# A centring matrix in place of a mean matrix, squares on ScalarE, masks ahead of scores, and new instruction lists, in an eight-core attention and feed-forward kernel

## The chip, the cores and the metric

The kernel runs on all 8 cores of one Trainium2 chip, one program on each core with its own data and no exchange between cores. The metric is the device time in microseconds of the slowest core.

## What is computed

The input is 4 sequences of 1024 tokens of width 128. First comes one causal attention with a residual and a layernorm, then six layers that each hold a windowed attention (16 heads of 64, window 32, rotary tables, l2-normed q and k) and a gated feed-forward part, then a last residual and layernorm:

```python
for i in range(DEPTH):                                   # 6
    x = attn_layer(shift_tokens(x), Wqkv[i], q_scale[i], k_scale[i], Wo[i]) + x
    x = ffn_layer(shift_tokens(x), ln_g[i], ln_b[i], W1[i], b1[i], W2[i], b2[i]) + x

def ffn_layer(x, g, bln, W1, b1, W2, b2):
    mu = x.mean(-1, keepdims=True)
    var = ((x - mu) ** 2).mean(-1, keepdims=True)
    xn = (x - mu) / jnp.sqrt(var + 1e-05) * g + bln
    hg = xn @ W1 + b1
    a, gate = jnp.split(hg, 2, -1)
    return a * jax.nn.gelu(gate, approximate=False) @ W2 + b2
```

The change touches the layernorm at the head of the feed-forward part (`mu`, `x - mu`, the squares) and the order of all the rest.

## The kernel before, in words

Two cores share a sequence. Each core works on 640 tokens, 5 tiles of 128, so six layers make 30 tiles T = 0 to 29 (`ALL`). Stage 1 (the first attention) is written out ahead of them. After that the kernel is a software pipeline: every engine has one list of steps, each step a small function of a tile T or of a feed-forward chunk f, and it runs its list strictly in order. Steps wait for one another through counting semaphores. The lists are written out by hand for the first and last tiles and as a loop of `at_tile`, `at_chunk` and `at_weights` calls for those between (`at_tile` acts for 3 <= T < 25).

The steps of one tile:

- `fetch` (ScalarE L925, L926, VectorE L1212, L1213) splits the input tile into `xs_hi` and `xs_lo`. `project_k`, `project_q` and `values` (TensorE, L646 to L648) multiply them with the split weights, each 512 columns wide, three matmuls to a bank.
- `square_k` and `square_q` (ScalarE L952, L957), `sum_k`, `sum_q`, `floor_k` and `floor_q` (VectorE L1264 to L1277) and `norm_k`, `norm_q` (GpSimd L471, L476, a power of -0.5) make the l2 norms. `rotate_*` (VectorE L1232, L1236), `add_k`, `add_q` (GpSimd L480, L484), `scale_k` (VectorE L1282) and `scale_q` (GpSimd L489) make k and q. `split_weights` (GpSimd L338) works on the next layer's weights in between.
- `turn_q`, `turn_k`, `turn_p` and `turn_o` (TensorE L625) transpose. ScalarE copies the results out (`copy_*`, L935, L975, L981).
- `scores(T, j)` fills bank 4 + j: a bf16 matmul with the mask (L682), then 16 small ones (L686) that add to it. It waits for the bank and for the copies of q and k, and only then issues the mask. `top` (VectorE L1287) takes maxima, `lower` (TensorE L697) subtracts them, `exps` (ScalarE L1000) makes the probabilities.
- `weigh` (TensorE L707) multiplies with the values. `total`, `inverse` and `share` (VectorE L1298 to L1309) normalise, `outputs` (TensorE L716) projects, `add_x` (VectorE L1314) adds the residual. The banks 4 and 5 that `weigh` fills are free for the masks of the next tile when `share` is done.

The steps of one feed-forward chunk f (per layer two of 256 columns and one of 128, so 18 in all, of which the first two tiles make the first, the next two the second, the last one the third):

- `shift` (VectorE L1320, L1321) copies with a shift into `ysh`. `mean` (TensorE L724) puts the mean in PSUM, `centre` (VectorE L1327) subtracts it and writes `xc`, `squares` (GpSimd L494) squares `xc`, `variance` (TensorE L730) sums over partitions, `add_eps` (VectorE L1332), `deviation` (GpSimd L500, the power), `diagonal` (VectorE L1338), `spread` (TensorE L737) and `normed` (VectorE L1346) scale. All use PSUM bank 4 (`LN_BANK`), which is also a bank of scores and of `weigh`, so `mean(f)` waits until `exps(T, 0)` has read it, and the next `weigh` waits for `normed(f)`.
- `gain` (ScalarE), `low_part` (VectorE L1351), `up(f, j)` for three j (TensorE L750 to L752), `gates` (ScalarE L1017, Gelu, behind a table load), `hidden` (VectorE L1356), `down` (TensorE L761), `add_y` (VectorE L1363).

GpSimd's list in the middle reads `add_k, add_q, norm_k, squares, deviation, norm_q, scale_q` for each tile, with a chunk where one is due.

## Time and profile before

| what | value |
|---|---|
| three timed runs | 622.13, 622.94, 622.73 us; median 622.73 |
| the profiled execution's own time | 622.78 us |
| its span, slowest core (core 0) | 621.0 us |
| spans of the 8 cores | 617.1 to 621.0 us |
| mean granted TensorE clock of core 0 | 0.975 |
| one layer in the middle, from one `add_y` to the same a layer on | 90.4 us |

The span is the time from the first to the last instruction of the slowest core. The device time holds some 1.8 us around it. All rows shown are of core 0.

### The profile page before, as it was taken

Reading aid. Unit: us, or ns where it says so; the run is one execution under the profiler, and the core shown is the slowest. Engines: PE = TensorE matmul, PEld = TensorE weight load, DVE = VectorE, ACT = ScalarE, POOL = GpSimd, SP = SyncE. Lnnn points to the kernel's source line nnn. Section 1 sums busy time; section 2 is a strip of 40 time slices with the busy share of each in tenths; the row PEclk is TensorE's granted clock in tenths of the full one; section 3 lists DMA queues with packets and bytes.
Section 4 is the critical chain, followed back from the end, with each engine's and each line's share of the span. In section 5 each row is a group of like instructions: output and inputs, shape, how many; then the busy total and the mean of one; then the engine's idle time right before and its main releaser. Section 6 shows DMA issues by size and latency. Waiting matters only on the chain.

```text
span 621.0 us, 17685 instructions; the slowest of 8 cores (617.1 to 621.0 us)
## 1 busy us (share of the span) xinstructions
PE 568.1 (91%) x6675; PEld 468.6 (75%) x6675; DVE 506.8 (82%) x872; ACT 413.5 (67%) x696; POOL 467.4 (75%) x234
## 2 busy tenths in 40 slices
PE   5955899999999999999999999999999989999984
PEld 2654678878788888788787888788887768787873
DVE  0757799899898899898798998798988888998454
ACT  3612576877777768677858678767687847676741
POOL 7446898887788877888876988877898787777411
PEclk9967999999999999999999999999999999999996
DMA  8320434334333354433344343243333213223200
GB/s 230 97 86 13 107 88 104 91 89 132 89 92 91 80 117 104 102 94 93 81 114 119 93 103 78 73 123 109 89 98 82 52 40 74 79 69 82 70 2 21
DMA packets 34590, 55.09 MB, mean 89 GB/s; under 512 B 9806, under 2 KB 14156, under 8 KB 34508
## 3 DMA queue, kind: packets, MB, share of 16 engines
q1 hardware_dynamic: 31258, 50.45, 32.2%
q10 hardware_dynamic: 3250, 3.52, 2.0%
q8 instruction: 55, 0.90, 0.7%
q14 instruction: 27, 0.22, 0.1%
HBM read 22.14 MB, written 0.33 MB: 36 GB/s over the span
## 4 chain that ended last, share of the span: by engine, by line
PE 45%; POOL 24%; DVE 15%; issue 11%; ACT 3%; DMA 1%; SPq 0%; DVEq 0%; POOLq 0%; ACTq 0%
PE ps L625 10%; POOL rn L476 7%; POOL rn L471 7%; PE ps L686 6%; POOL t L489 5%; PE ps L716 4%; PE ps L646 3%; PE ps L761 3%; DVE t L1236 3%; PE ps L707 3%; PE ps L648 3%; PE ps L647 3%; DVE t L1232 2%; DVE ss L1264 2%; PE ps L750 2%
## 5 line engine op out<-in xcount | busy, mean ns | idle before, releaser
L471 POOL TENSOR_TENSOR rn<-ss,half 128x16 f32<-128x16 f32 x30 | 87.3, 2910 | 19.3 <-DVE ss L1273 17.9
L476 POOL TENSOR_TENSOR rn<-ss,half 128x16 f32<-128x16 f32 x30 | 87.1, 2904 | 13.7 <-DVE ss L1277 13.7
L1232 DVE TENSOR_TENSOR t<-ps,rot 128x1024 f32<-128x1024 f32 x60 | 73.1, 1219 | 17.9 <-ACT sq L952 13.6
L480 POOL TENSOR_TENSOR t<-t 128x1024 f32<-128x1024 f32 x30 | 73.0, 2433 | 12.8 <-DVE t L1236 12.7
L484 POOL TENSOR_TENSOR t<-t 128x1024 f32<-128x1024 f32 x30 | 71.1, 2371 | 13.2 <-DVE t L1236 13.0
L1236 DVE TENSOR_TENSOR t<-ps,rot 128x512 f32<-128x512 f32 x120 | 76.6, 680 | 0.0
L625 PE MATMUL ps<-ident,t 128*128 128x128 f32 x480 | 66.1, 278 | 6.9 <-POOL t L489 5.9
L975 ACT COPY kpad<-ps 64x512 f32<-64x512 f32 x120 | 69.7, 580 | 3.8 <-PE ps L625 1.5
L625 PEld LDWEIGHTS ps<-ident,t 128*128 128x128 f32 x480 | 54.6, 142 | 19.0 <-POOL t L489 10.2
L686 PE MATMUL ps<-kpad,qT 128*32 128x128 f32 x1920 | 64.9, 276 | 0.0
L646 PE MATMUL ps<-wqk_lo,xs_hi 128*128 128x512 f32 x120 | 55.2, 460 | 10.0 <-DVE xs_lo L1213 10.0
L686 PEld LDWEIGHTS ps<-kpad,qT 128*32 128x32 f32 x1920 | 48.8, 110 | 16.4 <-issue 16.4
L489 POOL TENSOR_TENSOR t<-t,rn 128x1024 f32<-128x1024 f32 x30 | 57.1, 1904 | 4.5 <-POOL rn L476 0.4
L707 PE MATMUL ps<-vbd,pT 128*32 128x128 f32 x1920 | 58.6, 274 | 1.8 <-DVE ysh L1346 1.7
L707 PEld LDWEIGHTS ps<-vbd,pT 128*32 128x32 f32 x1920 | 50.9, 110 | 12.1 <-issue 10.7
L716 PEld LDWEIGHTS ps<-oT,wo 128*128 128x128 f32 x480 | 57.9, 192 | 1.3 <-issue 0.6
L716 PE MATMUL ps<-oT,wo 128*128 128x128 f32 x480 | 58.6, 276 | 0.2 <-ACT oT L935 0.2
L935 ACT COPY pT<-ps 128x512 f32<-128x512 f32 x60 | 32.6, 589 | 33.3 <-PE ps L625 33.1
L935 ACT COPY oT<-ps 128x512 f32<-128x512 f32 x60 | 32.5, 589 | 32.2 <-PE ps L625 32.2
L1000 ACT ACTIVATE prob<-ps 128x512 f32<-128x512 f32 x60 | 35.7, 598 | 24.0 <-PE ps L697 23.7
L1287 DVE TENSOR_REDUCE nmax<-ps 128x8 fp32r<-128x512 f32 x60 | 41.2, 686 | 10.0 <-PE ps L686 9.2
L648 PE MATMUL ps<-wqk_hi,xs_hi 128*128 128x512 f32 x120 | 49.0, 409 | 0.0
(133 smaller groups left out, 1428.9 us busy)
## 6 DMA issues: line engine op xcount, KB each, us to landing
vbd<-vsb SPq DMA_DIRECT2D x480, 64.0 KB, 2.0
raw<-in_wqkv SPq DMA_DIRECT2D x18, 512.0 KB, 3.8
rot<-in_rot SPq DMA_DIRECT2D x6, 640.0 KB, 5.2
wo<-in_wo ACTq DMA_DIRECT2D x5, 512.0 KB, 3.5
raw<-in_w SPq DMA_DIRECT2D x6, 341.0 KB, 3.2
qk_sc<-in_qk_sc SPq DMA_DIRECT2D x6, 128.0 KB, 5.6
w<-in_w ACTq DMA_DIRECT2D x5, 128.0 KB
t<-in_xT SPq DMA_DIRECT2D x1, 512.0 KB, 3.2
```

The source lines that it names most:

```text
L471: nc.gpsimd.tensor_tensor(rn[:, T % 2, 1, :], ss[:, T % 2, 1, :], half[:, :], ALU.pow).then_inc(k_norm, 1)
L476: nc.gpsimd.tensor_tensor(rn[:, T % 2, 0, :], ss[:, T % 2, 0, :], half[:, :], ALU.pow).then_inc(q_norm, 1)
L480: nc.gpsimd.tensor_tensor(t1[:, 1, :], t1[:, 1, :], t2[:, 1, :], ALU.add).then_inc(k_added, 1)
L484: nc.gpsimd.tensor_tensor(t1[:, 0, :], t1[:, 0, :], t2[:, 0, :], ALU.add).then_inc(q_added, 1)
L489: nc.gpsimd.tensor_tensor(by_head(t1[:, 0, :]), by_head(t1[:, 0, :]), per_head(rn[:, T % 2, 0, :]), ALU.mult).then_inc(q_ready, 1)
L625: mm = nc.tensor.transpose(ps[:, bank, m * P:(m + 1) * P], src[:, o:o + P], ident[:, :])
L646: nc.tensor.matmul(ps[:, bank, :], xs_hi[:, T % 2, :], lo, start=True, stop=False)
L686: mm = nc.tensor.matmul(ps[w * WIN:(w + 1) * WIN, 4 + j, (m % 4) * P:(m % 4 + 1) * P], qT[:, T % 2, m, w * WIN:(w + 1) * WIN], kpad[:, m, ...
L707: mm = nc.tensor.matmul(ps[w * WIN:(w + 1) * WIN, 4 + m // 4, (m % 4) * P:(m % 4 + 1) * P], pT[:, m, w * WIN:(w + 1) * WIN], vbd[:, T % 2, ...
L716: mm = nc.tensor.matmul(ps[:, 1, 0:P], wo[:, m, :], oT[:, m, :], start=(m == 0), stop=(m == PAIRS - 1))
L1232: nc.vector.tensor_tensor(by_head(t1[:, g, :]), src, cos, ALU.mult).then_inc(done, 1)
L1236: nc.vector.tensor_tensor(by_head(t2[:, g, :])[:, :, e:e + DH // 2], src[:, :, DH // 2 - e:DH - e], sin, ALU.mult).then_inc(done, 1)
```

## The change

TensorE multiplies the shifted input with a centring matrix (identity less 1/128), so PSUM holds the difference from the mean at once. ScalarE squares it from PSUM and copies it to `xc`. VectorE's `centre` and GpSimd's `squares` are gone. Variance and the spread reciprocal go to the other half of the bank, columns 256 on, since the difference is still to be read. `variance` now waits for both of ScalarE's steps. The two masks of a tile are a step of their own, which waits for the banks alone. The tiles that the loops cover stay the same, but the first three and the last five tiles and the end of stage 1 are written out anew, and the loops have another order.

```diff
@@ GpSimd
-                def squares(f):
-                    w = chunk_cols(f)[1]
-                    pool.wait_ge(xc_ready, f + 1)
-                    nc.gpsimd.tensor_tensor(sqc[:, 0:w], xc[:, 0:w], xc[:, 0:w], ALU.mult).then_inc(sqc_ready, 1)
@@ TensorE
+                def masks(T):
+
+                    mask = maskw[:, 0:512] if T % TILES == 0 else maskw[:, 512:1024]
+                    for j in range(2):
+                        take(pe, 4 + j, (exp_done, 2 * T + j + 1))
+                        nc.tensor.matmul(ps[:, 4 + j, :], identb[:, :], mask, start=True, stop=True)
+
                 def scores(T, j):
...
-                    take(pe, 4 + j, (exp_done, 2 * T + j + 1))
...
-                    nc.tensor.matmul(ps[:, 4 + j, :], identb[:, :], mask, start=True, stop=True)
...
-                def mean(f):
+                def centre(f):
...
-                    nc.tensor.matmul(ps[:, LN_BANK, 0:cols], mean_w[:, :], ysh[:, 0:cols], start=True, stop=True).then_inc(mean_done, 1)
+                    nc.tensor.matmul(ps[:, LN_BANK, 0:cols], centre_w[:, :], ysh[:, 0:cols], start=True, stop=True).then_inc(centred, 1)
 
                 def variance(f):
 
+                    pe.wait_ge(xc_ready, f + 1)
                     pe.wait_ge(sqc_ready, f + 1)
@@ ScalarE
+                def squares(f):
+                    cols = chunk_cols(f)[1]
+                    act.wait_ge(centred, f + 1)
+                    nc.scalar.activation(sqc[:, 0:cols], ps[:, LN_BANK, 0:cols], ACT.Square).then_inc(sqc_ready, 1)
+
+                def keep_centred(f):
+                    cols = chunk_cols(f)[1]
+                    act.wait_ge(centred, f + 1)
+                    after(act, xr_ready, f)
+                    nc.scalar.copy(xc[:, 0:cols], ps[:, LN_BANK, 0:cols]).then_inc(xc_ready, 1)
@@ VectorE
-                def centre(f):
-                    cols = chunk_cols(f)[1]
-                    dve.wait_ge(mean_done, f + 1)
-                    dve.wait_ge(ysh_ready, 2 * f + 2)
-                    nc.vector.tensor_tensor(xc[:, 0:cols], ysh[:, 0:cols], ps[:, LN_BANK, 0:cols], ALU.subtract).then_inc(xc_ready, 1)
...
                 def normed(f):
                     cols = chunk_cols(f)[1]
+                    dve.wait_ge(xc_ready, f + 1)
                     dve.wait_ge(rb_done, f + 1)
```

The start of the new lists, GpSimd's and TensorE's:

```diff
+                keep(TILES - 3); keep_next(TILES - 2); keep_next(TILES - 1); add_k(0); add_q(0)
+                norm_k(0); norm_q(0); scale_q(0); split_weights(1, K_PIECE); norm_k(1)
...
+                last_probs(); last_values(); turn_x(2); turn_x(3); project_k(0)
+                turn_x(4); project_q(0, 0); values(0, 0); project_q(0, 1); values(0, 1)
+                project_k(1); masks(0); turn_k(0, 0); turn_k(0, 1); project_q(1, 0)
```

Three places of the new order follow. **First, TensorE at the scores of tile 14**, from `weigh(13)` on, the kernel before and then the change. L707 and L698 are `weigh`, L625 and L612 transposes (source `t` is q, `on` the attention output), L682 and L666 the masks, L686 and L677 the scores, L697 and L688 `lower`, L716 and L707 the outputs.

```order
L707 MATMUL ps<-vbd,pT 32x128 x32
L625 MATMUL ps<-ident,t 128x128 x8
L682 MATMUL ps<-maskw,identb 128x512
L686 MATMUL ps<-kpad,qT 32x128 x16
L625 MATMUL ps<-ident,on 128x128 x8
L682 MATMUL ps<-maskw,identb 128x512
L686 MATMUL ps<-kpad,qT 32x128 x16
L697 MATMUL ps<-nmax,identr 128x512
L716 MATMUL ps<-oT,wo 128x128 x8
```

```order
L698 MATMUL ps<-vbd,pT 32x128 x32
L612 MATMUL ps<-ident,t 128x128 x8
L666 MATMUL ps<-maskw,identb 128x512 x2
L612 MATMUL ps<-ident,on 128x128 x8
L677 MATMUL ps<-kpad,qT 32x128 x32
L688 MATMUL ps<-nmax,identr 128x512
L707 MATMUL ps<-oT,wo 128x128 x8
```

Both masks now stand ahead of `turn_o`, and both halves of the scores follow one another behind it.

**Second, TensorE at the mean of chunk 7**, some rows further on. L724 is `mean`, L715 `centre`, L730 and L722 `variance`, and the rows with `wqk` are `project_k(16)`.

```order
L648 MATMUL ps<-wv_hi,xs_hi 128x512
L724 MATMUL ps<-ysh,mean_w 128x256
L697 MATMUL ps<-nmax,identr 128x512
L646 MATMUL ps<-wqk_lo,xs_hi 128x512
L647 MATMUL ps<-wqk_hi,xs_lo 128x512
L648 MATMUL ps<-wqk_hi,xs_hi 128x512
L646 MATMUL ps<-wqk_lo,xs_hi 128x512
L647 MATMUL ps<-wqk_hi,xs_lo 128x512
L648 MATMUL ps<-wqk_hi,xs_hi 128x512
L730 MATMUL ps<-mean_c,sqc 128x1 x2
L625 MATMUL ps<-ident,prob 128x128 x8
```

```order
L633 MATMUL ps<-wv_lo,xs_hi 128x512
L634 MATMUL ps<-wv_hi,xs_lo 128x512
L635 MATMUL ps<-wv_hi,xs_hi 128x512
L715 MATMUL ps<-ysh,centre_w 128x256
L633 MATMUL ps<-wv_lo,xs_hi 128x512
L634 MATMUL ps<-wv_hi,xs_lo 128x512
L635 MATMUL ps<-wv_hi,xs_hi 128x512
L688 MATMUL ps<-nmax,identr 128x512
L722 MATMUL ps<-mean_c,sqc 128x1 x2
L633 MATMUL ps<-wqk_lo,xs_hi 128x512
L634 MATMUL ps<-wqk_hi,xs_lo 128x512
```

The matmul with the centring matrix has moved ahead of the second half of `values(15)`, and `variance` ahead of `project_k(16)` instead of behind it.

**Third, GpSimd at the same chunk.** L471 and L468 are `norm_k`, L494 the squares, L500 and L492 `deviation`, L476 and L473 `norm_q`, L489 and L486 `scale_q`.

```order
L471 TENSOR_TENSOR rn<-ss,half 128x16
L494 TENSOR_TENSOR sqc<-xc 128x256
L500 TENSOR_TENSOR rstd<-var,half 128x2
L476 TENSOR_TENSOR rn<-ss,half 128x16
L489 TENSOR_TENSOR t<-t,rn 128x1024
```

```order
L481 TENSOR_TENSOR t<-t 128x1024
L468 TENSOR_TENSOR rn<-ss,half 128x16
L492 TENSOR_TENSOR rstd<-var,half 128x2
L473 TENSOR_TENSOR rn<-ss,half 128x16
L486 TENSOR_TENSOR t<-t,rn 128x1024
```

The squares are gone from between `norm_k` and `deviation`.

On ScalarE `squares` and `keep_centred` stand behind `exps(T, 0)` and ahead of `copy_v(T + 1, 0)` and `exps(T, 1)`. On VectorE `add_x`, `shift` and `add_y` now stand ahead of `top(T, 1)`. The transfers on SyncE's queue keep their order.

## Rows read from the trace of the kernel before

**Rows 1.** The page, busy time by engine, and the granted TensorE clock in 40 slices.
```profile
PE 568.1 (91%) x6675; PEld 468.6 (75%) x6675; DVE 506.8 (82%) x872; ACT 413.5 (67%) x696; POOL 467.4 (75%) x234
...
PEclk9967999999999999999999999999999999999996
```

**Rows 2.** Busy time of each engine in one layer in the middle (table by stretches).
```profile
303.40:393.80 90.40, 87.41 (x1089) 73.64 (x1089) 79.93 (x134) 66.98 (x112) 74.62 (x36) 1.00 0.38 98
```

**Rows 3.** Waits of TensorE and its weight loads in that layer: us, times, longest.
```profile
PE ps L625 <- POOL t L489: 1.4, 3, 0.7
PE ps L682 <- DVE on L1309: 0.8, 2, 0.4
PE ps L646 <- DVE xs_lo L1213: 0.5, 2, 0.3
PE ps L707 <- DVE ysh L1346: 0.3, 1, 0.3
...
PEld ps L686 <- issue: 2.7, 10, 0.3
```

**Rows 4.** TensorE in order of time, tiles 14 and 15: start, duration, idle before.
```profile
311.96 1.09 PE L625 MATMUL ps<-ident,t 128*128 128x128 f32 x8
313.46 0.38 PE L682 MATMUL ps<-maskw,identb 128*128 128x512 bf16 x1 [0.40 <-DVE on L1309]
...
319.05 0.48 PE L646 MATMUL ps<-wv_lo,xs_hi 128*128 128x512 f32 x1
...
319.82 0.39 PE L646 MATMUL ps<-wv_lo,xs_hi 128*128 128x512 f32 x1
...
320.52 0.59 PE L724 MATMUL ps<-ysh,mean_w 128*128 128x256 f32 x2
...
329.15 1.09 PE L625 MATMUL ps<-ident,t 128*128 128x128 f32 x8 [0.23 <-POOL t L489]
```

**Rows 5.** GpSimd in order of time over the same chunk.
```profile
318.26 2.91 POOL L471 TENSOR_TENSOR rn<-ss,half 128x16 f32<-128x16 f32 x1
321.65 0.61 POOL L494 TENSOR_TENSOR sqc<-xc 128x256 f32<-128x256 f32 x1 [0.48 <-DVE xc L1327]
323.50 0.69 POOL L500 TENSOR_TENSOR rstd<-var,half 128x2 f32<-128x2 f32 x1 [1.23 <-DVE var L1332]
324.16 2.90 POOL L476 TENSOR_TENSOR rn<-ss,half 128x16 f32<-128x16 f32 x1
```

**Rows 6.** VectorE in order of time, from the residual to the shift of chunk 7.
```profile
319.33 0.29 DVE L1314 TENSOR_TENSOR yT<-ps,xT 128x128 f32<-128x128 f32 x1
...
319.97 0.29 DVE L1321 COPY ysh<-yT 64x256 f32<-64x256 f32 x1
```

**Rows 7.** Groups by line and shape, ScalarE: a read of 256 columns from PSUM.
```profile
L1017 ACT ACTIVATE gl<-ps,vec 128x256 f32<-128x256 f32 x24 | 11.4, 480 | 0.2
```

**Rows 8.** First tiles: TensorE at `project_k(1)` and `turn_q(3)`, GpSimd at `scale_q(1)` and `scale_q(2)`.
```profile
58.17 0.79 PE L646 MATMUL ps<-wqk_lo,xs_hi 128*128 128x512 f32 x1 [6.46 <-DVE xs_lo L1213]
...
112.43 1.09 PE L625 MATMUL ps<-ident,t 128*128 128x128 f32 x8 [0.48 <-POOL t L489]
...
77.66 1.91 POOL L489 TENSOR_TENSOR t<-t,rn 128x1024 f32<-128x1024 f32 x1
...
92.58 1.90 POOL L489 TENSOR_TENSOR t<-t,rn 128x1024 f32<-128x1024 f32 x1
```

**Rows 9.** Last tiles: GpSimd's `add_k(25)`, VectorE's `shift(13)`, TensorE at `mean(13)`, `variance(13)`, `scores(28, 0)`.
```profile
500.80 2.38 POOL L480 TENSOR_TENSOR t<-t 128x1024 f32<-128x1024 f32 x1
...
501.14 2.19 DVE L1320 COPY ysh<-yT 64x256 f32<-64x256 f32 x1
...
503.71 0.70 PE L724 MATMUL ps<-ysh,mean_w 128*128 128x256 f32 x2 [1.40 <-DVE ysh L1321]
...
506.60 0.61 PE L730 MATMUL ps<-mean_c,sqc 128*128 128x1 f32 x4 [0.58 <-POOL sqc L494]
...
569.79 0.38 PE L682 MATMUL ps<-maskw,identb 128*128 128x512 bf16 x1 [0.85 <-issue]
```

More of the change, by code:

```diff
@@ new lines, in _ @@
+                turn_q(4, 1); masks(4); turn_o(3, 0); turn_o(3, 1); scores(4, 0)
+                scores(4, 1); lower(4, 0); outputs(3); values(5, 0); centre(1)
+                values(5, 1); lower(4, 1); variance(1); project_k(6); turn_p(4, 0)
+                turn_p(4, 1); project_q(6, 0); spread(1); turn_k(5, 0); turn_k(5, 1)
+                project_q(6, 1); weigh(4); turn_q(5, 0); turn_q(5, 1); up(1, 0)
+                masks(5); turn_o(4, 0); turn_o(4, 1); scores(5, 0); scores(5, 1)
+                up(1, 1); lower(5, 0); up(1, 2); outputs(4); down(1)
@@ L814, in _ @@
-                for s in range(26, 41):
-                    at_tile(s - 18, scores, 0)
+                weigh(5); turn_q(6, 0); turn_q(6, 1); masks(6); turn_o(5, 0)
+                turn_o(5, 1); scores(6, 0); scores(6, 1); lower(6, 0); outputs(5)
+                centre(2); values(7, 0); variance(2); values(7, 1); lower(6, 1)
+                project_k(8); turn_p(6, 0); turn_p(6, 1); project_q(8, 0); spread(2)
+                turn_k(7, 0); turn_k(7, 1); project_q(8, 1); weigh(6); turn_q(7, 0)
@@ new lines, in _ @@
+                lower(25, 1); down(13); turn_p(25, 0); turn_p(25, 1); turn_k(26, 0)
+                weigh(25); project_k(27); project_q(27, 0); turn_k(26, 1); turn_q(26, 0)
+                masks(26); project_q(27, 1); turn_q(26, 1); scores(26, 0); scores(26, 1)
+                turn_o(25, 0); lower(26, 0); values(27, 0); turn_o(25, 1); centre(14)
+                project_k(28); variance(14); values(27, 1); lower(26, 1); project_q(28, 0)
+                spread(14); turn_p(26, 0); turn_p(26, 1); outputs(25); turn_k(27, 0)
@@ new lines, in _ @@
+                turn_k(27, 1); weigh(26); project_q(28, 1); turn_q(27, 0); turn_q(27, 1)
+                up(14, 0); up(14, 1); masks(27); turn_o(26, 0); turn_o(26, 1)
+                scores(27, 0); scores(27, 1); up(14, 2); lower(27, 0); values(28, 0)
+                outputs(26); lower(27, 1); down(14); centre(15); turn_p(27, 0)
+                values(28, 1); project_k(29); variance(15); turn_k(28, 0); turn_k(28, 1)
+                project_q(29, 0); project_q(29, 1); turn_q(28, 0); turn_p(27, 1); spread(15)
```

632 lines of the change are left out of this document (302 added, 330 removed).

## The prediction

> **What bounds the kernel now.** The page comes first: TensorE is busy for 91% of the span, VectorE 82%, GpSimd 75%, ScalarE 67%, and the granted clock is at its full level of 2.4 GHz in all slices but the first few and the last [rows 1]. A mean over stages can mislead, so the table by stretches comes next: in one layer in the middle TensorE is busy 87.41 of 90.40 us [rows 2]. In the middle the kernel is bound by TensorE, and all that any reordering can win there is its idle time of 3.0 us a layer and some lost starts. The waits of that layer say where the 3.0 us lie [rows 3]: 1.4 us in front of `turn_q`, which waits for GpSimd's `scale_q`; 0.8 us in front of the mask, which waits for `share`; 0.5 us in front of `project_k`, which waits for `xs_lo`; 0.3 us in front of `weigh`, which waits for `normed`. The first and the last tiles are different: there are idle stretches of 6.46, 1.40 and 0.85 us [rows 8, 9].
>
> A device time of 622.78 us belongs to the profiled execution with its span of 621.0 us, and the median of the runs is 622.73 us, so the two agree and the sum is made against 622.78.
>
> **The change part by part.**
>
> *The detour on GpSimd.* Between the end of `norm_k` (318.26 + 2.91 = 321.17) and the start of `norm_q` (324.16) lie 2.99 us [rows 5]: the wait for `xc`, the squares (0.61), the wait for the variance (1.23), the power (0.69). The new list has only `deviation` there, and TensorE issues `variance` before `project_k` rather than behind it, so its result should be there when `norm_k` ends. Then 2.99 shrinks to about 0.9, and `scale_q` and `turn_q` may come 2.1 us earlier. Needed are far fewer: the wait of `turn_q` is 1.4 us in three pieces, the longest 0.7 [rows 3]. Start to start the pieces cost a little more than the listed idle time: `turn_q` follows `weigh` by 1.88 us where nothing is late, and by 0.30 more where 0.23 is listed. With the 0.3 in front of `weigh`, which needs the same layernorm chain, I count 1.9 us a layer won. GpSimd's own busy time falls by the 18 squares and VectorE's by the 18 subtractions, which buys nothing by itself, as neither is the bound.
>
> *Masks.* A mask no longer waits behind the copies of q. In the middle that is no gain: the mask at 313.46 waited for `share` [rows 4], `masks` waits for the same step, and the 0.8 us stay. What goes is one of two changes from 512-column matmuls to the small ones of the scores. The weight loads in front of the scores idle 2.7 us in 10 places in the layer [rows 3]; half of the places go. Part of this is hidden under the matmul before, so the bounds are 0 and 1.35; I take 0.5 us a layer, nearer to 0 because a mask starts 0.3 us before its scores and needs 0.2 of it for itself.
>
> *The centring matmul comes earlier and meets the shift.* Two of the three chunks of a layer now have it half a `values` behind `outputs`. Unstalled it would start at 319.82, while the residual started only at 319.33 and the second shift ended at 319.97 + 0.29 = 320.26 [rows 4, 6]. So the 256-column chunk stalls TensorE for 0.45 and, with the slower first matmul behind a gap, 0.5 us. The 128-column chunk has the shorter shift and loses about 0.35. The third has `down` ahead of it and loses nothing. Added: 0.85 us a layer.
>
> *Two reads on ScalarE ahead of the variance.* No row shows a Square or a copy of 256 columns from PSUM; the nearest is the Gelu of that shape, 480 ns, two in a row at a pitch of about 0.4 [rows 7]. From the end of the centring matmul to the end of the copy that makes 0.9 us and about 0.2 for the semaphores, 1.1 in all. TensorE has half of `values` and `lower` to do meanwhile, some 0.95. `variance` also waits for the copy, which it does not read, so it stalls by 0.15 to 0.3 us, in the chunk where a `fetch` is ahead of it on ScalarE by 0.4. Bounds are 0 and 0.6 each; I take 0.8 a layer. The page "VectorE: DVE Perf Modes" of the Trainium skill, section on the TRN2 errata, gives ScalarE 172 cycles and one per column from PSUM at 1.2 GHz, an estimate of 0.36 us for 256 columns; by it each stall would be 0.1 us smaller and the sum 1.5 us lower.
> Behind these two steps stand `copy_v(T+1, 0)` and `exps(T, 1)` on ScalarE's list, for which `turn_p` waits. They end about 2.3 us after the centring matmul, `project_k` ends 2.6 us after it, so this is covered by 0.3 us. It is the thinnest cover in the new order. No more table loads are needed, since the Squares of `square_k` already run between Exp and Gelu without one.
>
> *Moved on VectorE.* `add_x`, `shift` and `add_y` now precede `top(T, 1)`, for which `lower(T, 1)` waits. After `down` that is 0.5 of `add_y` and 0.6 of `top`, against 1.4 of `values` on TensorE: covered by 0.2 us, and `xs_lo` behind it stays as late as before. The three `hidden` steps come later, up to 0.25 us before `down` needs them. Both are taken as nothing.
>
> Sum of one layer: -1.9 - 0.5 + 0.85 + 0.8 = -0.75 us. Four layers lie between tile 3 and tile 23: **-3.0 us**.
>
> *The first tiles.* `project_k(1)` waits 6.46 us for `xs_lo`, which stood behind all sums of tile 0 on VectorE [rows 8]. It now stands behind one sum, and `project_k(0)` no longer waits for the last transpose of stage 1. But GpSimd works without a gap in tiles 1 and 2: `scale_q` comes at 77.66 and 92.58, 14.92 us apart, which is its work for one tile [rows 8]. So only the start of that series counts, and it moves by about 1 us, since its first sums wait for `project_q(0, 1)`, which does not move. With the squares' detour of chunk 0 gone I put `turn_q(3)` at 110.3 instead of 112.43: **-2.1 us**.
>
> *The last tiles.* The 1.40 us in front of `mean(13)` stay: the shift took 2.19 us instead of 0.28, until GpSimd's addition of 500.80 ended at 503.18 [rows 9], and the new list keeps that addition just ahead of it. The wait for the squares (0.58) shrinks by some 0.5. The 0.85 us in front of the mask of tile 28 was a wait for the copies of q behind it and goes. `down(15)` leaves the way of the last `lower`, about 0.3. Together **-1.7 us**. The very end, from the last `weigh` on, is one chain through all engines, and there a Square and a copy (0.7 us) take the place of a subtraction, a square on GpSimd and a hand-over (0.7): nothing.
>
> Total: 622.78 - 3.0 - 2.1 - 1.7 = **616.0 us**, 1.1% faster.
>
> **The rivals.**
> - *The new waits eat the old ones.* If centring and variance stall at their upper bounds (1.3 and 1.8 us a layer instead of 0.85 and 0.8), a layer gains nothing, or loses 0.7. With the ends that is 619 to 621.8 us. For it speaks that each new cover is 0.3 us or less.
> - *More is won.* If all of the issue time at the scores goes (1.35) and ScalarE keeps pace with the variance (0), a layer wins 2.4 us, the middle 9.6, and the time is 609.4 us. Against it speaks that the shift is late by rows, not by estimate.
> - *ScalarE becomes the bound at `exps(T, 1)`: slower.* The cover of 0.3 us at `turn_p` decides. If the two reads come 1.2 us later than I think, because `exps(T, 0)` behind its table load or the `fetch` behind `add_y` holds them, TensorE idles 0.9 us in each of 17 chunks: 616.0 + 15.3 = 631.3 us. For it speaks the strict order of the list, against it that ScalarE is the least busy engine.
> - *The shift meets GpSimd: slower.* [Rows 9] show a copy held for 1.9 us by an addition. The shift is now closer to TensorE's need, so each such meeting would cost its whole 1.9 us; in the 12 chunks with a thin cover 22.8 us, 638.8 us in all. Against it: in the middle the shift runs while GpSimd is at `norm_k` (318.26 to 321.17) and took 0.29 us [rows 5, 6], and it stays there, as `norm_k` starts at `floor_k`, just ahead of `add_x`. The page "SBUF — State Buffer" of the Trainium skill, section "Who interferes with whom", says that a VectorE copy in a 2-port mode and any GpSimd instruction take the shared ports in turn, the later one blocked to the end. By that rule the trace agrees for the addition; for the power of 16 columns it does not show it.
> - *That the change doesn't do what it says* is excluded by the order of its instructions.
>
> **How the numbers follow.** The forecast has 0.55, the first rival 0.2, the second 0.15, the two slower ones 0.06 and 0.04. A measurement of this kernel can tell 0.2%, 1.2 us. Of the first rival a third lies within that, the rest is faster. So faster 0.84, same 0.07, slower 0.09. The range leaves out the far part of the second rival and the slower ones: 609.5 to 622.0.
>
> **What would show it.** In the profile after: no waits above 0.2 us of `turn_q` for `scale_q` in the middle; new waits of TensorE for the second shift (0.3 to 0.5 us) in two chunks a layer and for ScalarE's copy ahead of `variance`; `norm_q` about 0.9 us behind `norm_k`; a layer of 89.6 us; the first layer's `turn_q(3)` at about 110. The prediction is wrong if a layer takes 90.4 or more, if TensorE waits for `exps(T, 1)` in chunk after chunk, or if the shift takes over 1 us in the middle.

## The result, and the profile of the changed kernel

The changed kernel takes 625.36 us in the median of 13 runs, against 623.12 us of the kernel before in 13 runs on the same chip: the ratio is 1.0034, with a 95% interval of 1.0022 to 1.0046. It is slower by 0.3%, where 1.1% faster was forecast. Some executions of any of these kernels are longer by 1.5% or more, mostly on the cores of one die, as 3 of these 13 (632 to 661 us); they count in the medians and not in the ratios and intervals. A kernel on eight cores is as slow as its slowest core, so the cores come first. Here is the view of spans and clocks; of the kernel before, all eight spans lay between 617.1 and 621.0 us.

```profile
core: us from the first to the last instruction, mean granted TensorE clock
core 0: 619.3 us, clock 0.986
core 1: 625.2 us, clock 0.978
core 2: 618.0 us, clock 0.986
core 3: 614.8 us, clock 0.989
core 4: 626.8 us, clock 0.975
core 5: 626.8 us, clock 0.978
core 6: 616.9 us, clock 0.988
core 7: 621.6 us, clock 0.983
```

The spread has grown from 3.9 to 12 us. Core 3 with 614.8 us (616.6 with the 1.8 us around the span) stands where the forecast wanted all of them; cores 4 and 5 are 12 us behind it on the same program and the same shapes. This profiled execution took 628.62 us, which is long for this kernel (the lowest of the 13 is 622.62), so its rows show what happens, and the medians say how much.

The middle of the run did about what was forecast. First a layer of core 3 in the table by stretches, then TensorE's waits in it; they answer to [rows 2] and [rows 3].

```profile
core 3: us, PE busy (x) PEld busy (x) DVE busy (x) ACT busy (x) POOL busy (x), PEclk, DMA share, GB/s
299.30:388.90 89.60, 87.82 (x1090) 73.84 (x1089) 79.63 (x132) 68.77 (x118) 73.81 (x33) 1.00 0.37 99
```

```profile
PE ps L666 <- DVE on L1320: 0.6, 2, 0.4
PE ps L633 <- DVE xs_lo L1224: 0.4, 2, 0.2
PE ps L715 <- DVE ysh L1332: 0.3, 1, 0.3
```

Each row gives who waited for whom, the us in total, the times and the longest. TensorE's wait for GpSimd's `scale_q` (1.4 us before) is gone, the wait for `share` is the old one under a new line (0.6 us instead of 0.8), the centring matmul waits 0.3 us for the second shift, and no matmul waits for ScalarE's copy or for `exps`. From `add_y` to `add_y` a layer of core 3 takes 89.4 to 90.1 us, mostly 89.6 to 89.9, where 90.4 is usual in the kernel before.

So the loss lies elsewhere, and only on some cores. On every core the time line of TensorE has idle stretches that [rows 8, 9] do not have. Here it is for core 4, the slowest (start, duration, in brackets the idle time before and who ended it):

```profile
143.13 0.71 PE L729 MATMUL ps<-sqc,ones 128*128 128x128 f32 x4 [1.32 <-DVE sqc L1343]
...
145.97 1.97 PE L612 MATMUL ps<-ident,t 128*128 128x128 f32 x8 [2.13 <-DVE t L1293]
...
174.95 0.38 PE L666 MATMUL ps<-maskw,identb 128*128 128x512 bf16 x1 [2.91 <-DVE on L1320]
...
554.46 0.48 PE L666 MATMUL ps<-maskw,identb 128*128 128x512 bf16 x1 [1.58 <-DVE on L1320]
```

And the table by stretches of the same core around the first two of them; the number behind the busy times is the granted clock.

```profile
141.00:143.00 2.00, 0.81 (x4) 0.32 (x3) 1.75 (x3) 1.76 (x3) 1.86 (x2) 1.00 0.44 108
143.00:145.00 2.00, 0.71 (x4) 0.52 (x4) 2.00 (x2) 0.00 (x0) 1.83 (x1) 1.00 0.42 99
145.00:147.00 2.00, 1.03 (x5) 1.03 (x6) 2.00 (x2) 0.00 (x0) 0.00 (x0) 0.50 0.41 98
147.00:149.00 2.00, 2.00 (x8) 1.39 (x6) 1.43 (x4) 1.75 (x4) 0.00 (x0) 0.50 0.42 99
```

TensorE was busy 0.81 and 0.71 of 2 us, and then the granted clock went from 1.00 to 0.50 (2.4 to 1.2 GHz) and stayed there until 151.8 us, while the engine was fully busy again: the eight transposes at 145.97 take 1.97 us instead of 1.09. Looked at in stretches of 1 us, the eight cores of the kernel before show no clock under 0.98 between 66 and 590 us. The changed kernel has such falls on six of eight cores: near 168 (on cores 4 and 5: 176) on cores 0, 1, 2, 4, 5 and 7, near 145 on 4 and 5, near 236 on 1, near 550 on 1, 4 and 7, near 70 on 4 and 5. Cores 3 and 6 have none, and they are the two fastest.

Who makes TensorE idle? Near 140 us VectorE itself waits; here it is on core 4.

```profile
138.80 0.15 DVE L1337 TENSOR_SCALAR var<-ps 128x2 f32<-128x2 f32 x1
141.25 1.49 DVE L344 TENSOR_TENSOR rot<-rot,qk_sc 128x1280 f32<-128x1280 f32 x1 [2.29 <-DMA qk_sc<-in_qk_sc]
142.65 0.42 DVE L1343 TENSOR_TENSOR sqc<-ident,rstd 128x256 f32<-128x256 f32 x1
142.99 2.92 DVE L1293 TENSOR_TENSOR t<-t,rn 128x1024 f32<-128x1024 f32 x1
```

L344 is `next_rot`, the scaling of the next layer's rotary table. The table is loaded on SyncE's queue behind the 16 moves of v, and its last transfer was issued at 134.99 us. In the old list the step stood behind `total` and ran at 141.82 us on this core, and on no core did it wait; the new list has it ahead of `diagonal`, where VectorE comes at 138.95. In this layer it waited 1.1 to 2.3 us on cores 0 to 5, 0.8 on core 6 and nothing on core 7, and a layer later 2.4 us on core 1, 2.1 on core 7, 1.8 on core 5 and 1.2 on core 0. `diagonal` and `scale_k` stand behind it, and TensorE waits for both. The lateness also has a second price. The late `scale_k` (L1293, 2.92 us instead of 1.21) has run into GpSimd's `scale_q` on cores 4 and 5; of core 4:

```profile
142.75 2.08 POOL L486 TENSOR_TENSOR t<-t,rn 128x1024 f32<-128x1024 f32 x1
```

That makes the 2.13 us in front of the transposes. On core 1 a layer later it is `diagonal` that runs into it (2.15 us instead of 0.42).

Near 161 us, on all eight cores, it is the two copies of `shift(2)`. VectorE and then GpSimd of core 0:

```profile
161.05 1.28 DVE L1331 COPY ysh<-yT 64x128 f32<-64x128 f32 x1
162.36 1.83 DVE L1332 COPY ysh<-yT 64x128 f32<-64x128 f32 x1
...
166.67 1.21 DVE L1320 TENSOR_TENSOR on<-ps,rden 128x1024 f32<-128x1024 f32 x1
```

```profile
159.38 2.87 POOL L338 TENSOR_TENSOR wqk_lo<-raw,wqk_hi 128x1024 fp32r<-128x1024 f32 x1
162.21 1.90 POOL L486 TENSOR_TENSOR t<-t,rn 128x1024 f32<-128x1024 f32 x1
```

The first copy ends at 162.33, as GpSimd's split of the weights does (162.25), the second at 164.19, as `scale_q` does (164.11). Such a copy takes under 0.3 us elsewhere. `share(5)` (L1320) is late by that, and `masks(6)` waits 2.68 us for it.

### The profile page after: what moved, and what is told of

It reads as the page before. It is cut to its first block, busy times and chain, and to the rows that moved or that the text cites. A ratio compares the mean times of both kernels' runs of the same rounds, so it can differ in the third digit from the quotient of the medians.

```text
span 626.8 us, 17630 instructions; the slowest of 8 cores (614.8 to 626.8 us)
## 1 busy us (share of the span) xinstructions
PE 564.7 (90%) x6645; PEld 470.4 (75%) x6675; DVE 514.1 (82%) x854; ACT 423.0 (67%) x732; POOL 462.4 (74%) x216
## 4 chain that ended last, share of the span: by engine, by line
PE 55%; DVE 13%; issue 8%; SPq 8%; ACT 7%; DMA 4%; POOL 4%; DVEq 0%; ACTq 0%; POOLq 0%
PE ps L612 11%; PE ps L677 7%; SPq L406 7%; PE ps L707 6%; PE ps L698 5%; PE ps L633 3%; DMA qk_sc<-in_qk_sc 3%; PE ps L753 3%; PE ps L635 3%; PE ps L634 3%; PE ps L742 2%; ACT kpad L967 2%; PE ps L666 2%; PE ps L744 2%; PE ps L743 1%
## 5 line engine op out<-in xcount | busy, mean ns | idle before, releaser
L468 POOL TENSOR_TENSOR rn<-ss,half 128x16 f32<-128x16 f32 x30 | 87.1, 2904 | 36.3 <-DVE ss L1284 35.7
L473 POOL TENSOR_TENSOR rn<-ss,half 128x16 f32<-128x16 f32 x30 | 90.5, 3017 | 10.2 <-DVE ss L1288 10.1
L1247 DVE TENSOR_TENSOR t<-ps,rot 128x512 f32<-128x512 f32 x120 | 76.6, 680 | 0.0
L612 PE MATMUL ps<-ident,t 128*128 128x128 f32 x480 | 68.6, 281 | 6.4 <-DVE t L1293 3.3
L612 PEld LDWEIGHTS ps<-ident,t 128*128 128x128 f32 x480 | 54.1, 143 | 21.6 <-issue 9.4
L698 PE MATMUL ps<-vbd,pT 128*32 128x128 f32 x1920 | 59.9, 278 | 1.5 <-DVE ysh L1352 1.1
L677 PE MATMUL ps<-kpad,qT 128*32 128x128 f32 x1920 | 60.8, 280 | 0.0
L698 PEld LDWEIGHTS ps<-vbd,pT 128*32 128x32 f32 x1920 | 51.8, 111 | 11.4 <-issue 10.7
L486 POOL TENSOR_TENSOR t<-t,rn 128x1024 f32<-128x1024 f32 x30 | 57.3, 1910 | 3.5
L707 PE MATMUL ps<-oT,wo 128*128 128x128 f32 x480 | 58.7, 275 | 0.2 <-ACT oT L927 0.2
L707 PEld LDWEIGHTS ps<-oT,wo 128*128 128x128 f32 x480 | 57.4, 192 | 1.3 <-issue 0.7
L677 PEld LDWEIGHTS ps<-kpad,qT 128*32 128x32 f32 x1920 | 52.2, 112 | 6.0 <-issue 5.2
L634 PE MATMUL ps<-wqk_hi,xs_lo 128*128 128x512 f32 x120 | 48.2, 401 | 0.0
```

The costliest lines, as they stand in the source:

```text
L468: nc.gpsimd.tensor_tensor(rn[:, T % 2, 1, :], ss[:, T % 2, 1, :], half[:, :], ALU.pow).then_inc(k_norm, 1)
L473: nc.gpsimd.tensor_tensor(rn[:, T % 2, 0, :], ss[:, T % 2, 0, :], half[:, :], ALU.pow).then_inc(q_norm, 1)
L612: mm = nc.tensor.transpose(ps[:, bank, m * P:(m + 1) * P], src[:, o:o + P], ident[:, :])
L677: mm = nc.tensor.matmul(ps[w * WIN:(w + 1) * WIN, 4 + j, (m % 4) * P:(m % 4 + 1) * P], qT[:, T % 2, m, w * WIN:(w + 1) * WIN], kpad[:, m, ...
L698: mm = nc.tensor.matmul(ps[w * WIN:(w + 1) * WIN, 4 + m // 4, (m % 4) * P:(m % 4 + 1) * P], pT[:, m, w * WIN:(w + 1) * WIN], vbd[:, T % 2, ...
L707: mm = nc.tensor.matmul(ps[:, 1, 0:P], wo[:, m, :], oT[:, m, :], start=(m == 0), stop=(m == PAIRS - 1))
```

## The experiments

The first theory: waits at three places in VectorE's list, each followed by a fall of the clock on some cores, hide a gain that is there. The second: the steady layers gained less than they seem. The third: some cores were disturbed, whatever the kernel. Ratios are to the kernel before on the same chip.

**rot_later**: the table's step one tile later.

```diff
-  add_eps(1); next_rot(9); diagonal(1); scale_k(5)
+  add_eps(1); diagonal(1); scale_k(5)
...
+  next_rot(9); diagonal(2)
...
-  at_tile(s - 53, next_rot)
+  at_tile(s - 54, next_rot)
```

> Edit: the changed kernel with next_rot, VectorE's scaling of the rotary table, one tile later in its list (prologue and loop). First theory (list waits and the clock): VectorE reached next_rot(9) before the table's transfer had landed and stood for 1.05 to 2.29 us on seven of eight cores, and on cores 1, 4 and 5 TensorE's granted clock then fell to 0.50 for some 7 us. With the step later no wait of L344 on the transfer is left, no clock below 1 stands between 138 and 160 us or between 230 and 245 us on any core, the slowest cores come 3 to 6 us earlier: about 621, ratio to the kernel before 0.994 to 0.999. The fall after 166 us stays on most cores. Second theory (the cost lies in the steady layers, new waits at centre and variance): no change, ratio 1.003. Third theory (some cores are merely disturbed, whatever the kernel): the falls move to other places and the ratio stays 1.003.

Measured: 637.12 us, ratio 1.0245 (1.0227 to 1.0263). This is a clear miss, and it says more than a hit would have. No wait of L344 for the transfer is left, as expected, but one tile later the step pushes two others of VectorE beside GpSimd's work. VectorE of core 0 (L1224 is the second half of `xs_lo`, L1293 is `scale_k`), GpSimd and TensorE:

```profile
251.29 2.48 DVE L1224 TENSOR_TENSOR xs_lo<-xT,xs_hi 64x128 fp32r<-64x128 f32 x1
253.80 2.81 DVE L1293 TENSOR_TENSOR t<-t,rn 128x1024 f32<-128x1024 f32 x1
```

```profile
251.26 2.35 POOL L338 TENSOR_TENSOR wqk_lo<-raw,wqk_hi 128x1024 fp32r<-128x1024 f32 x1
253.58 1.95 POOL L486 TENSOR_TENSOR t<-t,rn 128x1024 f32<-128x1024 f32 x1
```

```profile
256.67 1.97 PE L612 MATMUL ps<-ident,t 128*128 128x128 f32 x8 [4.56 <-DVE t L1293]
```

0.29 became 2.48 us, 1.21 became 2.81, TensorE stood for 4.56 us, and on all eight cores the clock fell during this stretch or right behind it, at 254 to 257 us. The same comes again a layer later (4.6 us at 352 us), and with 2.4 us in the next. The place of a step against GpSimd's list is worth more than the step.

**shift_later**: `shift(2)` from behind `total(5)` to behind `floor_q(7)`.

> Edit: the changed kernel with shift(2) behind floor_q(7) instead of behind total(5) in VectorE's list. First theory: at 160 us the two copies of shift(2), 64x128 elements each, took 1.28 and 1.83 us on all eight cores, ending as GpSimd's weight split and scale_q end, where such a copy takes under 0.3 us elsewhere; share(5) came 2.7 us late and TensorE stood 2.7 to 3.1 us at the masks (L666), whereupon its clock fell on six of eight cores. Moved, the wait shrinks to under 0.8 us, no clock below 1 stands between 160 and 185 us, and each core gains 2.5 us of wait and 1.5 to 2 us of half clock: about 621, ratio 0.994 to 0.999. The waits for the rotary table and their falls stay. Second theory (the steady layers): 1.003. Third theory (disturbed cores): 1.003 less at most 0.4%.

Measured: 623.01 us, 1.0014 (0.9992 to 1.0036). The 2.68 us in front of `masks(6)` are gone and no clock falls between 160 and 185 us on any core; in their place TensorE waits 1.44 us for the shift at `centre(2)`. The spans of seven cores are 614.5 to 617.3 us. The eighth has 621.8: there the table came late (a wait of 3.00 us at L344) and the clock fell at 145. The part of the expectation on the trace holds; its time was 2 us too low, and in the profiled execution it is one late core that sets it.

**both_later**: both edits.

> Edit: both, next_rot one tile later and shift(2) behind floor_q(7). First theory: the gains add; no fall is left but the short one behind 545 us on some cores and perhaps the one near 70 us; 613 to 617, ratio 0.984 to 0.991. Second theory: 1.003. Third theory: about 1.00.

Measured: 635.68 us, 1.0194 (1.0177 to 1.0211). The miss is that of rot_later over again.

**filled_wait**: the wait is kept and TensorE is given work in it.

```diff
+  for _again in range(5 if (n, T, j) == ("q", 6, 1) else 1):
       for m in range(4):
           mm = nc.tensor.transpose(...)
```

> Edit: the changed kernel with the four transposes of turn_q(6, 1) issued five times over into the same bank (16 more transposes, about 2.1 us of TensorE at full clock) in the stretch where it stood 2.7 us at the masks. Extra work, so it cannot gain by itself. It separates the wait from the clock. First theory: the wait at L666 shrinks to 0.6 to 1 us, the end of share(5) stays where it was, and the clock does not fall between 160 and 185 us on any core: the time falls by the 1.5 to 2 us that the half clock cost, ratio about 1.000; the rest of the slowdown stays. If the clock's fall had nothing to do with the idle stretch, it falls all the same and the time is the same or 1 us more, ratio 1.003 to 1.005.

Measured: 624.59 us, 1.0028 (1.0013 to 1.0044). In front of the masks 0.93 to 1.16 us of idle time are left, and the clock stays at 1.00 there on all eight cores. In the kernels that leave this wait as it was (2.68 to 3.09 us) it fell on six of eight cores (the changed kernel), two (rot_later), two (table_early) and five (masks_behind), 15 of 32. The table by stretches of core 0, first of the changed kernel, then of this one:

```profile
166.00:169.00 3.00, 1.06 (x5) 0.75 (x6) 3.00 (x5) 0.00 (x0) 2.17 (x1) 0.87 0.44 105
169.00:172.00 3.00, 3.00 (x47) 2.57 (x49) 1.21 (x3) 1.17 (x2) 1.90 (x2) 0.56 0.54 141
```

```profile
166.00:169.00 3.00, 2.07 (x20) 1.48 (x21) 3.00 (x4) 0.91 (x2) 2.36 (x1) 1.00 0.46 110
169.00:172.00 3.00, 3.00 (x74) 2.79 (x74) 2.71 (x5) 1.25 (x3) 2.11 (x1) 1.00 0.46 124
```

`share(5)` ends 3.8 us behind `weigh(5)` in both kernels, so the idle time is what went. Idle time is thus what makes the clock fall, though not each time. The device time hardly moved, because this kernel has other waits, followed by falls near 69, 144, 235 and 549 us, most of them at the table. With 1.000 expected, 1.0028 (up to 1.0044) would also fit the rival's 1.003 to 1.005, that the fall has nothing to do with idle time; it is the traces that speak against that.

**table_early**: on SyncE's queue the table's load goes ahead of the moves of v of its step; VectorE's list stays.

```diff
+  if i == 0 and 1 <= l < LAYERS - 1:
+      load_rot(sp, l + 1)
   if tile_at(s, 1) is not None:
       move_v(tile_at(s, 1))
-  if i == 0 and 1 <= l < LAYERS - 1:
-      load_rot(sp, l + 1)
```

> Edit: the changed kernel; on SyncE's queue the rotary table of the next layer (load_rot) is issued ahead of the 16 transfers of v of the same step instead of behind them, so some 8 to 11 us earlier. VectorE's list is untouched, since a later place of its step there (rot_later) met GpSimd's instructions and cost 4.6 us a layer. Theory one (the wait for the landing of the table is what makes TensorE idle near 140 and 235 us): no wait of L344 on the transfer is left on any core, no granted clock below 1 near 145 or 235 us; the fall near 168 us stays on most cores; median 620 to 622, ratio 0.996 to 1.000, against 1.0034 of the changed kernel. Theory two (that wait is hidden, and the falls come anyway): ratio 1.003. Theory three: the earlier transfer delays the moves of v that follow it on the queue, and weigh waits 1 to 3 us more per layer: ratio above 1.005.

Measured: 621.01 us, 0.9971 (0.9959 to 0.9983), as expected. The table is issued at 111 to 114 us instead of 131 to 135, some 20 us earlier and not 8 to 11. L344 waits for no transfer on any core, and all spans lie between 615.8 and 617.9 us. The only falls left, near 167 us, are on cores 0 and 4, not on most cores as expected, though all eight have the wait of 2.68 to 2.91 us in front of `masks(6)`: what the clock does behind one and the same wait differs from core to core and from execution to execution.

**shift_and_share**: shift_later, and `share(26)` ahead of `floor_k(28)`. In the changed kernel this small step (L1284) shows the same meeting near 541 us, here on core 3, VectorE and GpSimd:

```profile
540.62 2.37 DVE L1284 TENSOR_SCALAR ss<-ss 128x16 f32<-128x16 f32 x1
542.91 1.21 DVE L1320 TENSOR_TENSOR on<-ps,rden 128x1024 f32<-128x1024 f32 x1
```

```profile
540.59 2.37 POOL L477 TENSOR_TENSOR t<-t 128x1024 f32<-128x1024 f32 x1 [0.63 <-DVE t L1247]
```

> Edit: shift(2) behind floor_q(7), as in shift_later, and share(26) ahead of floor_k(28) in VectorE's list. At 540.6 us floor_k(28), 128x16 elements, took 2.37 us beside GpSimd's add_k (2.37 us, same end) where it takes 0.17 us elsewhere, share(26) came behind it and TensorE stood 1.35 us at the masks. Theory one (a small VectorE step on SBUF alone waits for the end of GpSimd's instruction, and what stands behind it in the list is late): share(26) comes 2.2 us earlier, the 1.35 us wait of L666 near 544 us is gone, no clock fall near 550 us on any core, 0.8 to 1.4 us less than shift_later (623.0): 621 to 622, ratio 0.998 to 1.000. Theory two (the end is bound elsewhere): no difference to shift_later, 1.0014.

Measured: 621.25 us, 0.9982 (0.9968 to 0.9996), as expected; against shift_later the intervals overlap, so the gain of this edit alone is not shown by the time. The wait of 1.35 us in front of the masks is gone on all cores. No core has a fall near 550 us, but the trace of shift_later has none there either, with the wait in place.

**three_edits**: table_early, shift_later and `share(26)` ahead of `floor_k(28)`. The diff is those three.

> Edit: table_early, shift_later and share(26) ahead of floor_k(28) together. Theory one (waits at three places and the clock falls behind them ate the gain of the rest): no fall is left but the one near 70 us on one or two cores, all cores between 613 and 617 us; device time 615.5 to 618, ratio 0.989 to 0.993; this is the time that the prediction wanted (616.0). Theory two (the steady layers did not gain): 620 or more, ratio above 0.996.

Measured: 617.85 us (617.55 to 618.10), 0.9922 (0.9908 to 0.9937). The spans are 613.1 to 615.9 us and no clock falls between 66 and 590 us on any core. The six times lie within 0.55 us, where those of the changed kernel range over 6 us and more. The second theory wanted over 0.996, and the third has no room, as the falls went with the waits at three different places.

**masks_behind**: the changed kernel with the masks behind the transposes of o again, in the loop.

```diff
-  at_tile(s - 18, masks)
   at_tile(s - 19, turn_o, 0)
   at_tile(s - 19, turn_o, 1)
+  at_tile(s - 18, masks)
```

> Edit: the changed kernel with the masks of a tile behind the transposes of o again, directly ahead of the scores, in the loop alone (15 tiles, three layers). The prediction put the place of the masks at 0.5 us per layer: 90.1 us a layer instead of 89.6 between 300 and 480 us on undisturbed cores, 1.5 us in all, ratio 1.005 to 1.007. Rival: the place of the masks is worth nothing (the two transitions cost the same in sum): layer 89.6, ratio 1.003. Second rival: the masks ahead wait for share (0.8 us where they wait) and the place costs; behind, the layer falls to 89.2 or less.

Measured: 629.29 us, 1.0086 (1.0049 to 1.0124), where 1.005 to 1.007 was expected. The three layers of core 0 that the edit touches take 90.48, 90.79 and 90.73 us, 272.0 in all; those of three_edits, which has no late table in them, take 269.6. The early masks are worth some 0.8 us a layer, not 0.5. The waits of one such layer of core 0 show a part of it:

```profile
PE ps L612 <- ACT qT L927: 0.9, 3, 0.4
PE ps L633 <- DVE xs_lo L1224: 0.4, 2, 0.2
PE ps L612 <- DVE on L1320: 0.4, 1, 0.4
```

TensorE waits 0.9 us for ScalarE's copies of q, in front of transposes, which it does not do in the changed kernel; of the wait for `share` 0.4 us stay instead of 0.6. A further part is the weight loads in front of the scores, here in this kernel and then in three_edits, a layer of core 0 each:

```profile
PEld ps L677 <- issue: 2.1, 5, 0.4
PEld ps L677 <- issue: 0.8, 5, 0.2
```

[Rows 3] had 2.7 us in 10 places there. The forecast let half of the places go and so at most 1.35 us; the places went from 10 to 5, and the idle time fell by 1.9 us. How much of it TensorE felt is not measured by itself.

**wait_added**: three_edits with one added wait, to weigh wait and clock apart: the sum that `share(17)` needs is made three times.

```diff
+  for _again in range(2 if T == 17 else 0):
+      nc.vector.tensor_reduce(den[...], by_head(prob[:, :]), AX.X, ALU.add).then_inc(again, 1)
+      dve.wait_ge(again, _again + 1)
   nc.vector.tensor_reduce(den[...], by_head(prob[:, :]), AX.X, ALU.add).then_inc(den_ready, 1)
```

> Edit: three_edits (617.85 us, 0.9922, no granted clock below 1 between 66 and 590 us on any core) with total(17), the sum over the probabilities that share(17) needs, issued three times instead of once: 2.3 to 2.5 us more of VectorE ahead of share(17), once in the run, in a middle layer where TensorE has otherwise waits under 0.5 us. It asks whether one wait is enough for the clock to fall, and what both cost. Theory one: TensorE stands 2 to 2.9 us at the masks of tile 18 on every core, the clock falls to 0.50 for 3 to 4 us directly behind it on some of the cores, those have 1.5 to 2 us more, and the kernel, which is as slow as its slowest core, takes 621 to 622.5: ratio 0.997 to 1.000. Rival: the wait alone counts and the clock stays: 620 to 620.5, ratio 0.9955 to 0.9965.

Measured: 621.71 us, 0.9986 (0.9977 to 0.9995). The layer with the wait takes 92.27 and 92.31 us on the two cores whose clock stayed, and 93.59 to 93.93 on the six where it fell; in three_edits it takes 89.9. So the wait costs 2.4 us, and a fall adds 1.3 to 1.6. Core 2 and core 0, the same stretch:

```profile
384.00:386.00 2.00, 1.50 (x10) 1.33 (x12) 2.00 (x3) 0.00 (x0) 2.00 (x1) 1.00 0.44 105
```

```profile
384.00:386.00 2.00, 2.00 (x8) 1.44 (x8) 2.00 (x3) 0.00 (x0) 2.00 (x2) 0.50 0.41 98
```

Most of the idle time showed in front of `up` (1.8 us), not at the masks as expected, and this was followed by a fall on six cores of eight.

**short_split**: the changed kernel; GpSimd computes the low parts of 8 of 1024 columns of one weight piece, the rest is left out.

```diff
+  if (l, k) == (2, K_PIECE):
+      lo, raw_part, hi = lo[:, 0:8], raw_part[:, 0:8], hi[:, 0:8]
```

> Edit: the changed kernel; of the k piece of layer 2's weights the low parts of 8 columns alone are computed instead of 1024 (the rest is left out), so GpSimd's instruction of 2.87 us at 159.4 us takes some 0.2 us. VectorE's and TensorE's lists are those of the changed kernel, with shift(2) at its place. It asks whether it is GpSimd's instruction that holds the two copies of shift(2). Theory one: scale_q(6) now runs 159.6 to 161.5, the first copy waits some 0.5 us at most, the second takes 0.2 to 0.3 us, share(5) comes 2.3 to 2.7 us earlier, the wait of L666 near 167 us falls to under 0.6 us and no clock falls near 168 us: 621 to 623, ratio 0.998 to 1.001, as shift_later. Rival: the copies are slow for a reason of their own (their 64 partitions, their bank): 1.28 and 1.83 us again, ratio 1.003.

Measured: 621.78 us, 0.9972 (0.9951 to 0.9993). Core 3, VectorE (L1334 and L1335 are the two copies here) and GpSimd:

```profile
159.27 0.96 DVE L1334 COPY ysh<-yT 64x128 f32<-64x128 f32 x1
160.26 0.22 DVE L1335 COPY ysh<-yT 64x128 f32<-64x128 f32 x1
```

```profile
157.60 0.69 POOL L341 TENSOR_TENSOR wqk_lo<-raw,wqk_hi 128x8 fp32r<-128x8 f32 x1
158.25 1.90 POOL L489 TENSOR_TENSOR t<-t,rn 128x1024 f32<-128x1024 f32 x1
```

The first copy now ends as `scale_q` ends (160.15), the second is free and takes 0.22 us. It is GpSimd's instruction that holds them. The wait in front of the masks is 0.84 to 1.09 us instead of 2.7 to 3.1 (somewhat more than the 0.6 expected), and the fall near 168 is gone on all cores. The ratio is just below the 0.998 to 1.001 that was expected.

**squares_gpsimd**: three_edits with the squares on GpSimd again.

```diff
-  nc.scalar.activation(sqc[:, 0:cols], ps[:, LN_BANK, 0:cols], ACT.Square)
...
+  pool.wait_ge(xc_ready, f + 1)
+  nc.gpsimd.tensor_tensor(sqc[:, 0:w], xc[:, 0:w], xc[:, 0:w], ALU.mult)
```

> Edit: three_edits with the squares of the centred rows on GpSimd again (from xc, ahead of deviation in its list), no longer on ScalarE; one part of the change undone. The prediction put the detour over GpSimd at 1.9 us of stall per layer (1.2 between norm_k and norm_q beyond the 0.9 that stay, plus weigh and turn_q). By it: norm_q, scale_q and turn_q come about 1.3 us (128 wide) to 2 us (256 wide) later in the tiles with a chunk, TensorE waits at L612 on L486 1 to 2 us per layer, layer 90.8 to 91.8 us instead of 89.9; ratio 0.998 to 1.006. Rival: the cover is there anyway: ratio 0.992 to 0.994.

Measured: 642.25 us, 1.0319 (1.0301 to 1.0337), well outside. A layer takes 93.5 to 93.7 us, 3.7 more. The waits of TensorE on core 0 from 306 to 400 us begin with this row:

```profile
PE ps L724 <- POOL sqc L491: 3.3, 3, 1.4
```

`variance` waits in all three chunks, as GpSimd comes to the squares behind its 2.9 us of `norm_k`. In the old order `variance` stood later; the new order of TensorE can be had only with the squares on ScalarE, so this number prices the two together.

**more_edits**: three_edits and five more moves where it still waited over 1 us.

```diff
-  split_weights(1, K_PIECE); norm_k(1); add_k(1)
+  norm_k(1); add_k(1); split_weights(1, K_PIECE)
...
-  centre(2); values(7, 0); variance(2); values(7, 1)
+  values(7, 0); centre(2); values(7, 1); variance(2)
...
-  centre(13); lower(24, 1); values(25, 0); variance(13); values(25, 1)
+  lower(24, 1); values(25, 0); centre(13); values(25, 1); variance(13)
...
-  shift(13); top(24, 1)
+  top(24, 1); shift(13)
```

> Edit: three_edits, and: GpSimd's split of layer 1's k piece behind add_k(1) instead of ahead of norm_k(1); values(7, 0) ahead of centre(2), and values(25, 0) and lower(24, 1) ahead of centre(13), on TensorE; top(24, 1) ahead of shift(13) on VectorE. These are places where three_edits still has waits of TensorE over 1 us (1.15 us near 70 us, 1.44 us at 171 us, 1.12 us at 497 us). If the waits are what they seem, 2 to 3.5 us less: 614.5 to 616, ratio 0.987 to 0.989. Rival: a VectorE step on SBUF then meets another instruction of GpSimd, as in rot_later, and the gain is eaten: 0.991 to 0.996.

Measured: 618.71 us, 0.9932 (0.9920 to 0.9944), no better than three_edits. The waits at 171 and 497 us shrank from 1.44 and 1.12 to 0.74 and under 0.6 us, but near 68 us two waits of 1.03 and 1.15 became one of 2.52 us (on L1247, a step of `rotate_*`), and behind it the clock falls on cores 1, 2 and 7, whose first `add_y` comes 3 us later. three_edits is the best of the kernels run.

## Why the prediction was wrong

The step that failed is **the first tiles**, -2.1 us, together with **moved on VectorE**, taken as nothing. The first tiles were costed at `turn_q(3)`; the stretch from there to tile 8, where VectorE's moved steps make two new waits, was not costed at all. In the median of the cores the change is 2.2 us ahead at `turn_q(3)` and 2.0 us behind at the fourth `add_y`. The steps one by one:

- *First tiles up to `turn_q(3)`*: right in number, in part by luck. On core 0 it starts at 107.86 us, where 110.3 was forecast, but core 0 of the kernel before is no fair base: it was at half clock for 20.5 of the first 64 us, the others for 10 to 14, so its 112.43 us [rows 8] stand 2.4 us behind the median of the cores, 110.0. The median of the changed kernel is 107.8, so -2.2. Part of that is the clock and not the lists: the cores of the changed kernel were at half clock for 10.2 us there, most of those before for 13.6. Cores 4 and 5 are at 110.2 only, as their clock fell near 70 us, behind waits of 1.0 and 1.15 us within 2 us of one another (before: 0.85 and 1.27 us, 6 us apart).
- *From there to the end of the first layer*: not in the sum. At the fourth `add_y` the median core stands at 212.7 us, the kernel before at 210.7; where -2.1 was expected, there is +2.0. Core 3, with no fall there, has -1.1 against itself. table_early, shift_later and short_split show the two causes, a table not yet loaded and a shift behind GpSimd, and filled_wait the third, the clock.
- *The detour on GpSimd*, -1.9 a layer: the waits of `turn_q` and `weigh` are gone in the middle, as forecast. But `norm_q` follows the end of `norm_k` on core 0 by 2.2, 0.5 and 1.6 us in the three chunks of a layer, where 0.9 was forecast. In the longest of them there is again a meeting, on core 0:

```profile
322.23 1.49 DVE L344 TENSOR_TENSOR rot<-rot,qk_sc 128x1280 f32<-128x1280 f32 x1
```

```profile
322.28 2.00 POOL L492 TENSOR_TENSOR rstd<-var,half 128x2 f32<-128x2 f32 x1 [0.24 <-DVE var L1337]
```

  This power takes 0.70 us elsewhere, and 2.00 where `next_rot` started just before it. TensorE waits 0.4 us at `spread` in such a layer, and none where GpSimd came first.
- *Masks*, -0.5 a layer: masks_behind puts the early place at 0.8. The idle time of the weight loads fell by 1.9 us, over the bound of 1.35.
- *Centring meets the shift*, +0.85: listed idle 0.3 us a layer, in one chunk, not two.
- *Two reads ahead of the variance*, +0.8, and the cover of 0.3 us at `turn_p`: TensorE itself waits for neither in the middle, only its weight loads wait for `xc`, 0.7 us in two places. Square and copy take 0.39 and 0.37 us, where the sum went by rows of 480 ns.
- *VectorE's moves, nothing*: nearly so in the steady layers (the 0.4 us above). In the first layer and the last tiles they are the waits of 2.7, 1.1 to 2.3 and 1.35 us. `next_rot`, whose place changed, was not among the moves that were costed.
- *One layer*, -0.75: in three_edits, where nothing disturbs it, -0.8 in the mean of the three layers from the fourth to the thirteenth `add_y` (269.6 against 271.9 us); a single layer takes 89.8 to 89.9 there against 90.4 to 91.0. The terms were off in both directions and the sum close, which is in part luck. In the changed kernel cores 2, 3, 4 and 6 take 269.0 to 269.6 us for these three, where all cores took 271.8 to 272.1 before; the other four have 270.1 to 274.8, with the late tables of cores 1, 5 and 7 in it.
- *Last tiles*, -1.7: core 3 took 136.1 us from the thirteenth `add_y` to the end, before 136.3. In the median of the cores 0.4 us were lost. The 1.35 us in front of `masks(27)`, behind a `floor_k` held by GpSimd, ate what the 0.85 us at tile 28 gave, and cores 1, 4 and 7 lost another 1.5 to 2 us to the clock. Even in three_edits the median core wins 0.2 us there, not 1.7. The 0.9 to 1.4 us waits of the very end were not taken apart, so why this term is small stays open.

The rival *the shift meets GpSimd* had the mechanism that decided, and looked for it in the wrong place: it excluded it in the middle, rightly, and priced it at 12 chunks or none. One meeting in the first layer, a second in the last tiles and the late table were enough: each costs its wait, and a fall on the slowest of eight cores counts in full. The clock was no term of the forecast: its [rows 1] show full clock in the middle, and whether it holds when TensorE stands still for longer was not asked. With the three waits gone, three_edits still wins 4.6 us and not 6.8. In the two profiled executions it is 5.0: by the median cores 1.3 up to the fourth `add_y`, 2.3 in the three layers behind it and 0.2 in the last tiles, and 1.2 more because the slowest core of the kernel before was further behind its median.

The Trainium skill, page "SBUF — State Buffer", section "Who interferes with whom", says that a copy in a 2-port mode or a two-input step on SBUF and GpSimd's reads take turns, that whoever issues first holds the pair, and that a reduction never contends. The trace agrees in both directions: `floor_k` 2.37 us instead of 0.17, L344 over GpSimd's power, and `total` (a reduction, 1.21 us) unhurt beside the split at 159.92. It does not agree for the powers of 16 columns: on core 3 the first copy of the shift at 315.15 us took 0.28 us within GpSimd's `norm_k` (315.00 to 317.91).

## What to carry to other kernels

When lists are made anew, walk through each step that changed its neighbours, the rare ones first (a table once a layer, a weight piece in one tile): ask whether its transfer has landed, and which instruction of GpSimd runs beside it if it touches SBUF alone. Price a new idle stretch of TensorE by its length, and give a chance to 1.3 to 1.6 us more for the clock (measured for a fall of 3.4 us); on eight cores count that price in full even if only one core pays it. A forecast from one core is a forecast of that core, so read the spans of all cores before the rest of the profile.
